# Start-up fills on VectorE, masks and edge weights in PSUM: one change to a graph-attention and expert kernel

## The edit

- The eleven fills leave POOL. VectorE does them at the start of the block, in place of its fill of `keep_ps`, which it does later (after `count_first`, and only the first 1300 columns). The semaphore `s_zero` tells ScalarE and VectorE itself that they are done.
- POOL issues `load_keys` and the first 8 gathers (`HEAD`) of the first pass at once, then `load_first_last` and the three iotas (`prepare`), then the other 56 gathers.
- `list_f` and `list_i`, the masks of the list preparation, lie in `keep_ps` (PSUM). The scan that counts them takes a constant one as its first operand.
- The mask `hop_k` of `merge` lies in `hop_ps` in place of `keep_ps`; both are PSUM.
- ScalarE writes the weights three times: two heads to `hop_ps`, two heads to `keep_ps` (`of_edge`), and all four to `add` as before. VectorE's product reads the weights from PSUM and is two instructions of 512 elements in place of one of 1024. ScalarE then waits for `s_added`, VectorE's word that the product is done, ahead of the decays.

```diff
-                load_first_last()
-                g.iota(b_node[:], pattern=[[1, BINS]], base=0, channel_multiplier=BINS)
-                g.memset(n_last[:], 0.0)
-                g.memset(hold0[:], 0.0)
...
-                g.memset(sums[:, 1], 0.0).then_inc(s_block, 1)
-                g.memset(sums[:, 0], 0.0).then_inc(s_gc, 1)
-                g.sem_inc(s_free, 1)
+                def prepare():
+                    load_first_last()
+                    g.iota(b_node[:], pattern=[[1, BINS]], base=0, channel_multiplier=BINS)
+                    g.iota(list_w, pattern=[[1 << LOG_LIST, FIRST_LAST]], base=1 << LOG_LIST, channel_multiplier=0)
+                    g.iota(place_f[:], pattern=[[1, BINS]], base=0, channel_multiplier=0,
+                           allow_small_or_imprecise_dtypes=True).then_inc(s_gc, 1)
...
-                        gather(y, FR if first else FD)
                         if begin and not y:
+                            gather(y, HEAD)
+                            prepare()
+                            gather(y, FR, HEAD)
                             more_lists()
+                        else:
+                            gather(y, FR if first else FD)
...
-            hop_k = keep_ps[:, SUMS * F1:SUMS * F1 + WIDE].bitcast(I32)
+            hop_k = hop_ps[:, 0:WIDE]
+            of_edge = [b_mark.bitcast(F32), keep_ps[:, SUMS * F1:SUMS * F1 + WIDE]]
...
-            list_f = sums[:, 0].rearrange("p f x -> p (f x)")[:, 0:FIRST_LAST + 1]
+            list_f = keep_ps[:, 0:FIRST_LAST + 1]
...
-                    ck(v.tensor_tensor_scan(list_f[:, 0:n_all], list_f[:, 0:n_all], list_f[:, 0:n_all], 0.0, ALU.add, ALU.max))
+                    ck(v.tensor_tensor_scan(list_f[:, 0:n_all], one_f[:, 0:1].to_broadcast([P, n_all]), list_f[:, 0:n_all], 0.0,
+                                            ALU.mult, ALU.add))
...
-                    ck(v.tensor_tensor(add[:, :, 0:EXP, 1:F1], row[:, 0:H16].rearrange("p (h e) f -> p h e f", e=EXP),
-                                    add[:, :, EXP:EXP + 1, 1:F1].to_broadcast([P, HEADS, EXP, FR]), ALU.mult))
+                    for x, two_heads in enumerate(of_edge):
+                        last = v.tensor_tensor(add[:, 2 * x:2 * x + 2, 0:EXP, 1:F1],
...
+                    ck(last)
+                    v.sem_inc(s_added, 1)
...
-                v.memset(keep_ps[:], 0.0)
+                for x in (hold0, a_dst, peak, logit, add, hold1, n_last):
+                    v.memset(x[:], 0.0)
+                v.memset(sink[:], -BIG)
+                v.memset(run[:].rearrange("p x f -> p (x f)")[:, FIRST_LAST:OUTS * F1], 0.0).then_inc(s_zero, 1)
+                v.memset(sums[:, 1], 0.0).then_inc(s_block, 1)
+                v.memset(sums[:, 0], 0.0).then_inc(s_free, 1)
...
                                 count_first(ck)
+                                v.memset(keep_ps[:, 0:SUMS * F1], 0.0)
+                                ck(v.tensor_scalar(b_mark, b_node[:], KEY_LAST, LAST_KEY, ALU.logical_shift_left,
+                                                   ALU.bitwise_or))
                                 count_more()
...
-                        s.activation(add[:, :, EXP, 1:F1], under[:], ACT.Exp).then_inc(s_w, 1)
+                        s.activation(of_edge[0], under[:, 0:2], ACT.Exp)
+                        s.activation(of_edge[1], under[:, 2:4], ACT.Exp).then_inc(s_w, 1)
+                        s.activation(add[:, :, EXP, 1:F1], under[:], ACT.Exp)
                         s.wait_ge(s_fall, 1)
                         s.sem_clear(s_fall)
+                        s.wait_ge(s_added, 1)
+                        s.sem_clear(s_added)
```

More of the change, by code:

```diff
@@ L119 @@
 UNITS = 6
+HEAD = 8
 SEARCH = KC * (NI - 1) + 4
@@ L1478, in program @@
         s_fell = sem("s_fell")
+        s_zero = sem("s_zero")
         s_w = sem("s_w")
+        s_added = sem("s_added")
         s_packed = sem("s_packed")
@@ L1572, in flat @@
                 return x[:].rearrange("p h f -> p (h f)")
-            hop_k = keep_ps[:, SUMS * F1:SUMS * F1 + WIDE].bitcast(I32)
+            hop_k = hop_ps[:, 0:WIDE]
+            of_edge = [b_mark.bitcast(F32), keep_ps[:, SUMS * F1:SUMS * F1 + WIDE]]
+            of_edge = [x.rearrange("p (h f) -> p h f", f=FR) for x in of_edge]
             list_w = run[:].rearrange("p x f -> p (x f)")[:, 0:FIRST_LAST].bitcast(I32)
-            list_f = sums[:, 0].rearrange("p f x -> p (f x)")[:, 0:FIRST_LAST + 1]
+            list_f = keep_ps[:, 0:FIRST_LAST + 1]
             list_i = list_f.bitcast(I32)
@@ L1658, in load_last, with gather @@
                                          bass.IndirectOffsetOnAxis(ap=b_at[:, 0:1], axis=0)).then_inc(s_last, 16)
-                def gather(y, n):
-                    for t in range(n):
+                def gather(y, n, first=0):
+                    for t in range(first, n):
                         g.indirect_dma_start(got[:, y, t, :], None, tab_d[:, :],
@@ L1750, in count_first @@
                     v.tensor_scalar(b_first[:, 0:n_all], b_first[:, 0:n_all], NODE_AT, None, ALU.logical_shift_left)
-                    ck(v.tensor_tensor_scan(list_f[:, 0:n_all], list_f[:, 0:n_all], list_f[:, 0:n_all], 0.0, ALU.add, ALU.max))
-                    v.tensor_tensor(n_nodes[:], list_f[:, n_all - 1:n_all], list_f[:, n_all:n_all + 1], ALU.add)
+                    ck(v.tensor_tensor_scan(list_f[:, 0:n_all], one_f[:, 0:1].to_broadcast([P, n_all]), list_f[:, 0:n_all], 0.0,
+                                            ALU.mult, ALU.add))
+                    v.tensor_copy(n_nodes[:], list_f[:, n_all - 1:n_all])
                     ck(v.tensor_tensor(list_w, list_w, list_f[:, 0:n_all], ALU.add))
+                    ck(v.tensor_tensor(n_nodes[:], n_nodes[:], list_f[:, n_all:n_all + 1], ALU.add))
                     v.tensor_scalar(n_nodes[:], n_nodes[:], -1.0, float(n_all), ALU.mult, ALU.add)
@@ L1842, in compute @@
                     v.sem_clear(s_w)
-                    ck(v.tensor_tensor(add[:, :, 0:EXP, 1:F1], row[:, 0:H16].rearrange("p (h e) f -> p h e f", e=EXP),
-                                    add[:, :, EXP:EXP + 1, 1:F1].to_broadcast([P, HEADS, EXP, FR]), ALU.mult))
+                    for x, two_heads in enumerate(of_edge):
+                        last = v.tensor_tensor(add[:, 2 * x:2 * x + 2, 0:EXP, 1:F1],
+                                               row[:, x * H16 // 2:(x + 1) * H16 // 2]
+                                               .rearrange("p (h e) f -> p h e f", e=EXP),
+                                               two_heads.unsqueeze(2).to_broadcast([P, 2, EXP, FR]), ALU.mult)
+                    ck(last)
+                    v.sem_inc(s_added, 1)
                     v.wait_ge(s_fell, 1)
@@ L1861, in compute @@
                     ck(v.tensor_copy(hold1[:, :, 0:1], a_dst[:, :, n:n + 1]))
-                v.memset(keep_ps[:], 0.0)
+                for x in (hold0, a_dst, peak, logit, add, hold1, n_last):
[4 more added lines that the diff above has]
+                v.memset(sums[:, 0], 0.0).then_inc(s_free, 1)
+                v.wait_ge(s_zero, 1)
                 v.wait_ge(s_gc, 1)
@@ L1869, in _ @@
                 ck(v.tensor_copy(first_n[:, :, 0:P].rearrange("p h n -> p n h"), dst_n[:]))
-                v.wait_ge(s_gc, 2)
-                ck(v.tensor_scalar(b_mark, b_node[:], KEY_LAST, LAST_KEY, ALU.logical_shift_left, ALU.bitwise_or))
                 ck(v.tensor_scalar(b_pos[:], b_pos[:], float(FIRST_LAST - FR), None, ALU.add))
@@ L1923, in pair @@
                                 v.wait_ge(s_last, 16)
+                                v.wait_ge(s_gc, 2)
                                 count_first(ck)
+                                v.memset(keep_ps[:, 0:SUMS * F1], 0.0)
+                                ck(v.tensor_scalar(b_mark, b_node[:], KEY_LAST, LAST_KEY, ALU.logical_shift_left,
+                                                   ALU.bitwise_or))
                                 count_more()
@@ L1960, in _ @@
                 s.wait_ge(s_mw, 96)
-                s.wait_ge(s_gc, 2)
+                s.wait_ge(s_zero, 1)
                 def pair(i, work=(), got_before=0):
```

## The computation

```python
h = (x_flat @ W_gat).reshape(M, HEADS, NUM_EXPERTS)          # M tokens, 4 heads, 4 experts
e = leaky_relu(a_src[src] + a_dst[dst], 0.2)                  # 524288 edges and M loops
ee = exp(e - segment_max(e, dst)[dst])
alpha = ee / (segment_sum(ee, dst)[dst] + 1e-16)
agg = segment_sum(h[src] * alpha[:, :, None], dst) + b_gat
scores = layernorm(agg, ln_gamma, ln_beta).mean(over heads)   # 4 scores a token
w = softmax(top_k(scores, 2))
out = sum over experts of gate * (gelu(x @ W1 + b1) @ W2 + b2)
```

## Where the time went without the edit

| | us |
|---|---|
| median of three runs | 4042.65 |
| lowest and highest run | 4041.78, 4045.28 |
| the profiled execution, its own time | 4041.46 |
| span of its trace | 4039.6 |
| busy: PE, DVE, ACT, POOL | 2861.5, 2934.9, 1526.3, 1212.1 |

### Its profile

The page is one execution under the profiler, slowest core; times in us unless marked ns, Lnnn a source line. Parts: engine busy times, 40 slices in busy tenths (PEclk is TensorE's granted clock), DMA queues, the critical chain, the costliest instruction groups (busy, mean ns, idle before and its releaser), DMA issues. The chain is left out here.

```text
span 4039.6 us, 30219 instructions
## 1 busy us (share of the span) xinstructions
PE 2861.5 (71%) x8964; PEld 1444.2 (36%) x8964; DVE 2934.9 (73%) x5150; ACT 1526.3 (38%) x2234; POOL 1212.1 (30%) x1255
## 2 busy tenths in 40 slices
PE   6988797998999899989866812665644555545208
PEld 2433343344444344434334411332322333223108
DVE  8899978787889869798767556655544555446777
ACT  2432135454454444444456401333322333223227
POOL 0000000000000000000111167777777777777700
PEclk9989899999999999999976855877776777777659
DMA  5212132353636354655755721111111111111638
GB/s 187 73 63 109 58 98 66 121 184 110 198 119 211 121 164 150 203 164 154 281 168 198 232 33 18 54 52 39 49 39 47 49 40 48 39 26 18 33 136 323
DMA packets 336014, 452.09 MB, mean 112 GB/s; under 512 B 80413, under 2 KB 251816, under 8 KB 326890
## 3 DMA queue, kind: packets, MB, share of 16 engines
q1 hardware_dynamic: 289722, 390.77, 29.6%
q0 software_dynamic: 46128, 59.39, 7.5%
HBM read 340.18 MB, written 109.85 MB: 111 GB/s over the span
## 5 line engine op out<-in xcount | busy, mean ns | idle before, releaser
L1662 POOL DMA_INDIRECT big<-scratch_tab,big x1120 | 1093.0, 976 | 341.5 <-issue 331.7
L804 PE MATMUL in_ps<-tokens,w_in 128*128 128x512 f32 x2048 | 941.2, 612 | 21.4 <-ACT zst L1011 17.2
L1622 PE MATMUL hid_ps<-tokens,big 128*128 128x512 f32 x512 | 303.8, 724 | 699.6 <-ACT big L1956 677.4
L804 PEld LDWEIGHTS in_ps<-tokens,w_in 128*128 128x128 f32 x2048 | 395.3, 197 | 504.5 <-issue 504.5
L717 POOL MEMSET tokens<- 1x128 int32 x1 | 0.2, 196 | 1901.6 <-DVE tokens L1203 1901.6
L821 PE MATMUL out_ps<-w_out,big 128*128 128x512 f32 x1024 | 474.4, 606 | 4.7 <-DMA w_out<-in_m_WoutT 4.7
L1202 DVE TENSOR_TENSOR tokens<-tokens 128x1024 f32<-128x1024 f32 x380 | 465.0, 1224 | 9.7 <-ACT tokens L969 8.6
L1203 DVE TENSOR_TENSOR tokens<-tokens 128x1024 f32<-128x1024 f32 x380 | 464.8, 1223 | 0.0
L1622 PEld LDWEIGHTS hid_ps<-tokens,big 128*128 128x128 f32 x512 | 106.2, 231 | 788.5 <-ACT big L1956 685.3
L1833 DVE TENSOR_TENSOR logit<-big,a_dst 128x256 f32<-128x256 f32 x18 | 7.7, 426 | 436.0 <-ACT big L1967 435.5
L1638 PEld LDWEIGHTS y_ps<-big 128*128 128x128 f32 x2048 | 265.4, 210 | 109.9 <-issue 99.4
(11 more groups left out here) (386 smaller groups left out, 4266.6 us busy)
## 6 DMA issues: line engine op xcount, KB each, us to landing
w_out<-in_m_WoutT SPq DMA_DIRECT2D x256, 512.0 KB, 4.5
w_in<-in_m_WinT SPq DMA_DIRECT2D x128, 512.0 KB, 3.9
scratch_y<-ys SPq DMA_DIRECT2D x25, 1024.0 KB, 4.0
big<-scratch_tab,big POOLq DMA_INDIRECT x1120
tokens<-scratch_xt SPq DMA_DIRECT2D x8, 2048.0 KB, 9.3
scratch_sz<-zst SPq DMA_DIRECT2D x64, 256.0 KB, 4.7
gz<-scratch_sz SPq DMA_DIRECT2D x64, 256.0 KB, 5.0
ys<-scratch_y SPq DMA_DIRECT2D x9, 1024.0 KB, 11.4
```

What stands on the lines that cost most here:

```text
L804: last = t_.matmul(in_ps[:, z, :], w_in[:, n % WIN, k, :], xT[:, s % 2, k, :], start=(k == 0), stop=(k == KC - 1))
L1622: last = t.matmul(hid_ps[:, f], w1[:, e, f * P:(f + 1) * P], tokens[:, g * QW:(g + 1) * QW], start=True, stop=True)
L1662: g.indirect_dma_start(got[:, y, t, :], None, tab_d[:, :], bass.IndirectOffsetOnAxis(ap=src_at[:, y, t:t + 1], axis=0))\
```

## A guess before measuring

POOL's queue of gathers was taken to bound the kernel. From the profiled 4041.46 us, -14.6 - 13.7 + 1.6 = -26.7 gave 4014.8, and 1.2 for the median gave 4016; forecast 4009 to 4025, range to 4026.

## Measured

The edit saved 0.56% of the run time.

The changed kernel takes 4019.35 us, the median of five runs (4014.82 to 4021.5); the kernel before, beside it, 4042.61. The ratio is 0.9944, with an interval of 0.9933 to 0.9954: faster by 0.56%, inside the range and 3.4 us above the forecast. The profiled execution took 4014.82 us (span 4013.0), the fastest of the five, and the sum was made against a profiled execution: it gave 4014.8. By the medians the change is worth 23.3 us, by the two profiles 26.6.

What follows compares the result with a forecast made beforehand.

Steps and rivals of the forecast that it cites:

- Part 1: Start of POOL in the block: begins 8.55 us earlier, 2.8 given back, net 5.7 less; fills hold no gather.
- Part 2: First pass's list preparation: 12.0 us of holds go, slower masks make POOL wait some 3 us; 14.6 with the earlier start.
- 0 of "0 to 4": Load of `row_last` at the block's start: may come 0 to 4 us later, taken as 0.
- The holds left: List preparation in the first pass: about 1.2 of 13.2 us of gather holds stays.
- Part 3: VectorE's product with PSUM weights in two halves: 13.7 us of gather holds go, 1.6 added at the end.
- One input is in PSUM, so the 14 holds go: Step for the product beside the long stretch of gathers: a PSUM input ends 14 holds, 13.7 us.
- The tail: Last pass, behind the last gather: decays wait for the product, 1.6 us more, bounds 1.2 and 2.2.
- the product never held POOL: Rival on the product: the long gathers have another cause that stays; 13.0 us gained, 4030; chance 0.08.
- operands in PSUM free nothing: Rival on all PSUM operands: only the shorter start is left, 4.1 us gained, some 4039; chance 0.05.
- Gathers meet other holds: Rival across 16 passes: VectorE's shifted steps hold more gathers, slower, 4056 at 2.5 us more a pass; chance 0.04.
- The first pass gained 13.1, not half: Rival on the first pass: it gains only 7 us in place of 14.6, giving 4023; chance 0.15.

Runs made afterwards that it cites:

- halves_sbuf: The changed kernel with edge weights written in halves to SBUF and none to PSUM, product still in two halves; 4015.21 us, ratio 0.9955.
- whole_nudged: The changed kernel with the product in one piece again, both inputs in SBUF, and a one-column fill ahead of it; 4014.35 us, ratio 0.9941.
- sbuf_late: The changed kernel with SBUF weights, product still in two halves, and a fill of 1024 columns ahead of it; 4024.02 us, ratio 0.9962.
- start_only: The kernel before with only POOL's earlier key load and eight gathers and the fills on VectorE; 4035.66 us, ratio 0.9989.

## Afterwards

### Why the prediction was right, and where not

**Part 1** was right. POOL began 8.44 earlier; the load of `b_first`, the iotas and their gaps took 2.6 of it back (estimate 2.8). The fills held no gather, which no row of before could tell. By the Trainium skill (SBUF — State Buffer, section "Who interferes with whom") an operation of VectorE with at most one SBUF input, outside the modes with two ports, does not contend with GpSimd; the trace now agrees, with 0.94 to 0.96 beside fills of 1.14 and 1.34.

**Part 2** had the right mechanism, a wait of POOL that comes of slower masks, and was 1.5 short. The masks took 1.36 (1.35 forecast) and the fill 1.14 (1.1). Two small terms were mis-sized: `row_last` came 0.93 later, where I took 0 of "0 to 4", and that is nearly the whole difference between 2439.7 and the 2440.65 at which `b_at` was ready; and from there to POOL's load it was 0.84, where I took 0.3. The holds left were 1.9 against an estimate of 1.2, which cost nothing, since POOL was waiting anyway.

**Part 3** had the right size, 13.2 against 13.7, and a reason that was true but not needed. The step that failed is "One input is in PSUM, so the 14 holds go". The PSUM input does prevent holds, but nearly all of these would have gone without it: halves_sbuf kept one (1.45) and whole_nudged two (1.41). In the changed kernel itself only two gathers began in the middle of the product, 0.09 and 0.10 us into its second half; DVE, then POOL:

```profile
2489.42 0.68 DVE L1844 TENSOR_TENSOR add<-big,keep_ps 128x512 f32<-128x512 f32 x1
...
2489.51 0.95 POOL L1667 DMA_INDIRECT big<-scratch_tab,big  x1 [0.30 <-issue]
```

The other fifteen lay where a product from SBUF holds nothing either. L1731 had been the right witness for the PSUM input: before, each of its eight runs had an indirect DMA that began 0.15 to 0.19 into it and took 0.94 to 0.97, as here (DVE, POOL):

```profile
2459.49 1.22 DVE L1731 TENSOR_TENSOR work<-b_k,hop_ps 128x1024 f32<-128x1024 f32 x1
...
2459.68 0.95 POOL L1662 DMA_INDIRECT big<-scratch_tab,big  x1 [0.30 <-issue]
```

It told that PSUM helps, not that nothing else would.

What I overlooked stood in the rows: the gather that was held beside L1843 began 0.08 after it, and not all seventeen products of the long stretch held one, though all had gathers beside them. I counted 14 holds and did not ask why three products had none. What remains is that the changed kernel's product held no gather at any place tried (0.05 to 0.15 us into a half), while the nudged one still did (1.41 at 0.62).

**The tail** was to cost 1.6 and cost 1.2, the lower bound: ScalarE's exponentials ended under VectorE's own L1839, so that the 0.2 for them was not paid, and the two signals took 0.18 and 0.23 in place of 0.25 and 0.3. In this execution the last gather's data were also ready 4.04 us after its start and not 4.95; the other profiles lie from 3.5 to 4.6, so I take this for no work of the change. What follows the copy of `peak` was 0.5 shorter, without a cause that I know. So the stretch came out at -0.2.

**The rivals.** That the product never held POOL is out: the long gathers follow it at fixed places and go when it is moved. That operands in PSUM free nothing is out. "Gathers meet other holds" named the right thing, the 1.25 us grid, with the wrong sign: the shift took holds away. The first pass gained 13.1, not half.

### What to carry to other kernels

When two engines run in step, ask of each held instruction how long after the other's start it began, and look at the passes where it was not held: they tell whether a cure acts on the cause or on the timing. Undo one thing at a time afterwards, with the timing moved on purpose in both versions. And when work is moved off the bounding engine, add up what its new owner must finish before that engine's next wait, from the transfer that starts it on.

### What the runs showed of the hardware

An operation of VectorE with two SBUF inputs delays an indirect gather that begins after it, by order and not by overlap. Beginning 0.03 us or less after the product, a gather took 0.95; from 0.05 on it ended some 0.8 us after the operation did: 0.82 behind the whole product (1.95 at 0.09), 0.75 behind the 260-element scan (1.30 at 0.15). At 0.04, as the timelines print it, both occurred: 0.94 in sbuf_late (unrounded 0.041), 2.00 in start_only (0.047). When the gather came first, the product was hardly touched: 1.27 and 1.28 instead of 1.23 in the kernel before, at most 1.36 instead of 1.29 for two halves. With one input in PSUM neither a product (gathers 0.05 to 0.19 us from its start, L1731 among them) nor the scan (0.14 to 0.16) held any.

Two SBUF inputs are not the only case. The gather of 1.57 that is left in the changed kernel's list preparation (2384.40) began 0.11 into L1742, which has one SBUF input and an SBUF output; one that began 0.14 into L1759, with one SBUF input and a PSUM output, took 0.95. DVE, DVE, POOL:

```profile
2384.29 0.70 DVE L1742 TENSOR_SCALAR b_first<-b_first 128x1152 int32<-128x1152 int32 x1
2399.60 1.36 DVE L1759 TENSOR_SCALAR keep_ps<-run 128x1152 int32<-128x1152 int32 x1
...
2399.74 0.95 POOL L1667 DMA_INDIRECT big<-scratch_tab,big  x1 [0.30 <-issue]
```

Whether the output's place or the rate makes the difference (0.70 against 1.36 for the same 1152 elements), no run here separates.

The Trainium skill (SBUF — State Buffer, section "Who interferes with whom") says that issue order, not the shape of the operation, decides who blocks; the trace agrees on which of the two is late, but not that the loser blocks fully, since the product lost at most 0.07. The page's remark that `tensor_tensor` was seen not to stall such transfers does not hold for these indirect gathers: 1.95 instead of 0.95.
